# Cross attentions of a two-layer decoder: first two heads as units of their own, first turns and steps earlier, xT copied ahead of the root

**Profile.** The page is one execution under the profiler, slowest core; times in us unless marked ns, Lnnn a source line. Parts: engine busy times, 40 slices in busy tenths (PEclk is TensorE's granted clock), DMA queues, the critical chain, the costliest instruction groups (busy, mean ns, idle before and its releaser), DMA issues.

```text
span 192.4 us, 4047 instructions; the slowest of 8 cores (191.7 to 192.5 us)
## 1 busy us (share of the span) xinstructions
PE 167.7 (87%) x1505; PEld 99.7 (52%) x1522; DVE 118.5 (62%) x321; ACT 126.1 (66%) x221; POOL 81.6 (42%) x194
## 2 busy tenths in 40 slices
PE   7889889889988798999979996789867989999983
PEld 2466567567756554445448563334335544444552
DVE  5698887773346698785172657432756987832341
ACT  3276687458636739868539597996847388785560
POOL 8168888149892055235950002839500332210000
PEclk9999999999999999999999999999999999999999
DMA  4932000025995800000000000027300000000001
GB/s 63 278 120 14 0 8 4 6 82 120 227 212 118 249 17 0 3 0 3 3 2 3 0 0 0 0 85 131 34 0 3 2 2 0 3 3 3 0 0 34
DMA packets 7715, 8.82 MB, mean 46 GB/s; under 512 B 3465, under 2 KB 5705, under 8 KB 7689
## 3 DMA queue, kind: packets, MB, share of 16 engines
q1 hardware_dynamic: 6473, 5.88, 12.3%
q0 software_dynamic: 992, 2.36, 5.9%
q10 hardware_dynamic: 224, 0.26, 0.9%
HBM read 7.48 MB, written 0.98 MB: 44 GB/s over the span
## 4 chain that ended last, share of the span: by engine, by line
PE 60%; DVE 26%; ACT 9%; issue 4%; DVEq 0%
PE ps L689 12%; DVE mx L1482 9%; PE ps L643 6%; PE ps L616 5%; ACT probs L1184 4%; PE ps L491 3%; PE ps L1027 3%; PE ps L807 2%; PE ps L859 2%; PE ps L631 2%; PE ps L657 2%; PE ps L729 2%; PE ps L865 2%; PE ps L875 1%; PE ps L592 1%
## 5 line engine op out<-in xcount | busy, mean ns | idle before, releaser
L1184 ACT ACTIVATE probs<-ps 128x1024 f32<-128x1024 f32 (+3 forms) x51 | 45.6, 907 | 14.2 <-PE ps L667 8.3
L1482 DVE TENSOR_REDUCE mx<-ps 128x1 f32<-128x512 f32 x64 | 40.3, 684 | 8.5 <-PE ps L616 6.7
L491 PE MATMUL ps<-mask_qk,identb 128*128 128x512 bf16 x88 | 22.0, 379 | 0.4 <-issue 0.2
L616 PE MATMUL ps<-ks_c,qc 128*128 128x512 bf16 x56 | 19.9, 386 | 2.4 <-DVE mx L1482 2.0
L408 POOL CAST nat<-mx 128x4 bf16<-128x4 f32 x16 | 3.2, 202 | 43.2 <-DVE mx L1482 43.2
L689 PE MATMUL ps<-probs,v_c 128*32 128x256 f32 x256 | 19.2, 389 | 0.3
L643 PE MATMUL ps<-qc,ks_c 128*128 128x256 bf16 x128 | 19.3, 273 | 0.0
L1498 DVE RECIPROCAL rden<-ps 128x8 f32<-128x8 f32 x20 | 4.1, 205 | 23.6 <-PE ps L807 23.3
L643 PEld LDWEIGHTS ps<-qc,ks_c 128*128 128x128 bf16 x128 | 11.3, 98 | 5.1 <-issue 1.6
L491 PEld LDWEIGHTS ps<-mask_qk,identb 128*128 128x128 bf16 x93 | 9.2, 100 | 7.7 <-issue 0.4
L616 PEld LDWEIGHTS ps<-ks_c,qc 128*128 128x128 bf16 x64 | 5.8, 96 | 13.7 <-DVE mx L1482 9.3
(11 more groups left out here) (315 smaller groups left out, 379.7 us busy)
## 6 DMA issues: line engine op xcount, KB each, us to landing
chk<-ctx_all SPq DMA_DIRECT2D x1, 1344.0 KB, 18.1
ks_c<-parts_k_c POOLq DMA_DIRECT2D x8, 128.0 KB, 4.7
chk<-x_all SPq DMA_DIRECT2D x1, 1024.0 KB, 11.7
parts_k_c<-parts_ck POOLq DMA_DIRECT2D x2, 384.0 KB, 3.1
f2w<-w_f SPq DMA_DIRECT2D x1, 576.0 KB, 5.1
f1w<-w_f SPq DMA_DIRECT2D x1, 512.0 KB, 6.1
ks_c<-parts_k_c POOLq DMA_DIRECT2D x8, 64.0 KB, 6.8
rows<-bias_rows SPq DMA_DIRECT2D x1, 320.0 KB, 4.9
```

The source lines that it names most:

```text
L491: nc.tensor.matmul(bank(b), identb[:, :], mask_qk[:, :, :].rearrange("p a b -> p (a b)"), start=True, stop=True)
L616: return nc.tensor.matmul(o, pair_of(h)[base:base + n, qt * P:(qt + 1) * P], k_stack[k][base:base + n, h * SC:(h + 1) * SC], start=True, s ...
L1184: nc.scalar.activation(to, what_in, ACT.Exp, scale=SCALE, bias=eps_col[:, 2:3] if c.kind == "hyper" else 0.0).then_inc(A["exp"], 1)
L1482: return nc.vector.tensor_reduce(mx[:, f:f + 1], src, AX.X, ALU.max, negate=True)
```

**Old kernel.**

| what | value |
|---|---|
| time before, median of 3 runs | 195.05 us (194.84 to 197.24) |
| profiled execution, its own time | 194.32 us |
| span of its cores | 191.7 to 192.5 us |
| busy share of the span | PE 87%, DVE 62%, ACT 66%, POOL 42% |
| chain that ended last, by engine | PE 60%, DVE 26%, ACT 9%, issue 4% |
| costliest lines of that chain | PE L689 12%, DVE L1482 9%, PE L643 6%, PE L616 5% |
| granted TensorE clock of its cores | 0.991 to 1.0 |

**Task.**

```python
x = x + L0_attn(layernorm(x))                 # a0: differential causal attention
x = x + L0_xattn(layernorm(x), ctx_768)       # c0: cross attention (below)
x = x + L0_ffn(layernorm(x))                  # f1
x = x + L1_attn(layernorm(x))                 # a1: hyperbolic attention
x = x + L1_xattn(layernorm(x), ctx_768)       # c1: cross attention and its MLP
x = x + L1_ffn(layernorm(x))                  # f2

# cross attention of one element: x [256, 128], ctx [512, 96], 16 heads of 8
q = (x @ Wq + bq).reshape(B, Nq, 16, 8).transpose(0, 2, 1, 3)
k = (ctx @ Wk + bk).reshape(B, Nkv, 16, 8).transpose(0, 2, 1, 3)
v = (ctx @ Wv + bv).reshape(B, Nkv, 16, 8).transpose(0, 2, 1, 3)
attn = einsum('bhqd,bhkd->bhqk', q, k) * 8 ** -0.5
attn = softmax(clip(attn, -1e4, 1e4))         # c0 clips, c1 does not
x = einsum('bhqk,bhkd->bqhd', attn, v).reshape(B, Nq, 128) @ Wo + bo
```

**Modification.** The cross attentions get nine units in place of eight: head 0, head 1, and then pairs. The first two have half a pair's 128 rows each, so their maxima are turned into, and their steps read, 64 rows only. The keys of `turn_key` and `step_key` for the first four units are smaller: steps 0 to 5 stood at 9.5, 11.5, 13.5, 15.5, 17.5 and 19.5 fills and stand at 5.5, 8.5, 11.6, 13.6, 16.4 and 18.4; from step 6 on (21.5) they are the same. Turns stood at 7.4, 11.4, 15.4 and 19.4, and stand at 4.4, 6.4, 10.4, 14.8 and 19.4. The stacks of the first pair of heads have a bank and a copy of their own. `xT_act` comes before `norm_act` in c0 and c1, so ScalarE copies the transposed x before it takes the root of the variance. The fillers in `norm_pe` of c1 are 27 in place of 20, and those after the fills of c1 stop after 6 fills in place of 10. c0's copy of the sum of squares goes with unit 2 in place of unit 1.

```diff
--- before.py
+++ after.py
@@ -56,9 +56,9 @@
 
 
 WARM = dict(a0=12, a1=18, c1=6)
-STACK_BANK = (1, 2, 3, 0)
+STACKS = ((7, 0, 1), (1, 0, 1), (2, 0, 2), (3, 0, 2), (0, 0, 2))
 GRAMS = (0, 21, 4)
-NORM_WARM = dict(f1=5, a1=12, c1=20, f2=6)
+NORM_WARM = dict(f1=5, a1=12, c1=27, f2=6)
 TURN_WARM = dict(c0=2, f1=2, a1=4, c1=2, f2=2)
 TAIL_WARM = dict(c0=0, a1=2, c1=2)
 PIECE = 256
@@ -98,12 +98,12 @@
     c.ring = 2 * c.spg
     c.kv_heads = KVH if kind == "causal" else 16
     c.has_max = kind != "hyper"
-    c.units = dict(causal=4, cross=8, hyper=0)[kind]
+    c.units = dict(causal=4, cross=9, hyper=0)[kind]
     c.unit_heads = c.heads // max(c.units, 1)
     c.unit_cols = c.unit_heads * TILES
     c.unit_steps = c.unit_heads // c.hps
     c.unit_fills = 6 if kind == "causal" else 4
-    c.fills = c.units * c.unit_fills
+    c.fills = 2 * c.heads if kind == "cross" else c.units * c.unit_fills
     c.lead = 6 if kind == "causal" else 5.2
     c.turn_lag = 0.2 if kind == "cross" else 0.6
 
@@ -114,18 +114,32 @@
     return c
 
 
+def unit_heads(u):
+
+    return (u, u + 1) if u < 2 else (2 * u - 2, 2 * u)
+
+
+def unit_of(t):
+    return t if t < 2 else t // 2 + 1
+
+
 def step_key(c, t):
 
     if not c.has_max:
         return float(t)
+    if c.kind == "cross":
+        u = unit_of(t)
+        first, end = unit_heads(u)
+        return 2 * end + {0: 3.5, 1: 4.5, 2: 3.6, 3: 4.4}.get(u, c.lead + 0.3) + 2 * (t - first)
     u, i = divmod(t, c.unit_steps)
     return c.unit_fills * (u + 1) + c.lead + c.unit_fills * i / c.unit_steps + 0.3
 
 
 def turn_key(c, u):
 
-    last = c.kind == "cross" and u == c.units - 1
-    return c.unit_fills * (u + 1) + c.turn_at + (0.12 if last else 0)
+    if c.kind == "cross":
+        return 2 * unit_heads(u)[1] + {0: 2.4, 1: 2.4, 2: 2.4, 3: 2.8, c.units - 1: c.turn_at + 0.12}.get(u, c.turn_at)
+    return c.unit_fills * (u + 1) + c.turn_at
 
 
 def product_steps(c):
@@ -390,6 +404,10 @@
             last = c.kind == "cross" and g == c.groups - 1
             return bank(4 if last else 6)[:, (g % 2) * S:(g % 2 + 1) * S]
 
+        def unit_rows(u):
+
+            return slice(HALF * u, HALF * (u + 1)) if u < 2 else slice(0, P)
+
         def turn_bank(c, g):
 
             return 5 if c.kind == "cross" and g == c.groups - 1 else 7
@@ -399,12 +417,12 @@
 
         def maxima_at(u, part):
 
-            return nat[:, 0, 0:QH, STACK + part].rearrange("p (t h) -> p h t", t=TILES)[:, 2 * u:2 * u + 2, :]
+            return nat[:, 0, 0:QH, STACK + part].rearrange("p (t h) -> p h t", t=TILES)[:, slice(*unit_heads(u)), :]
 
         def split_pair_max(eng, op, A, c, u, count):
 
-            n = c.unit_cols
-            src, left = (x.rearrange("p (h t) -> p h t", t=TILES) for x in (mx[:, u * n:(u + 1) * n], m_rest[:, u % 2, 0:n]))
+            first, end = (TILES * h for h in unit_heads(u))
+            src, left = (x.rearrange("p (h t) -> p h t", t=TILES) for x in (mx[:, first:end], m_rest[:, u % 2, 0:end - first]))
             op.tensor_copy(maxima_at(u, 0), src).then_inc(A["m_split"], 1)
             eng.wait_ge(A["m_split"], 4 * count - 3)
             op.tensor_tensor(left, src, maxima_at(u, 0), ALU.subtract).then_inc(A["m_split"], 1)
@@ -597,14 +615,16 @@
                 J = query[k]
                 pe.wait_ge(J["h"], 3 * (r + 1))
                 pe.wait_ge(J["l"], r + 1)
-                for b, at in enumerate(STACK_BANK):
-                    for i in range(2):
+                pair = 0
+                for at, first, n in STACKS:
+                    for i in range(first, first + n):
                         for j in range(TILES):
-                            h = j * 16 + 4 * b + 2 * i
+                            h = j * 16 + 2 * (pair + i - first)
                             last = nc.tensor.matmul(bank(at)[:, i * S + j * P:i * S + (j + 1) * P],
                                                     nat[:, 0, h:h + 2, :].rearrange("p c s -> p (c s)"), identb[:, :],
                                                     start=True, stop=True)
                     last.then_inc(J["tp"], 1)
+                    pair += n
 
             def score_fill(k, f, n=STACK):
 
@@ -639,9 +659,10 @@
                 slot, q, kk = ps[:, 2 * (t % 2):2 * (t % 2) + 2, :], q_stack[k][:, :], k_stack[k][:, :]
                 if c.kind == "cross":
                     flat = slot.rearrange("p a n -> p (a n)")
+                    own = unit_rows(unit_of(t))
                     for kt in range(c.key_tiles):
-                        last = nc.tensor.matmul(flat[:, kt * S:(kt + 1) * S], kk[:, t * SC + kt * P:t * SC + (kt + 1) * P],
-                                                pair_of(t), start=True, stop=True)
+                        last = nc.tensor.matmul(flat[:, kt * S:(kt + 1) * S], kk[own, t * SC + kt * P:t * SC + (kt + 1) * P],
+                                                pair_of(t)[own, :], start=True, stop=True)
                     return last
                 if c.kind == "hyper":
                     for j in range(TILES):
@@ -718,12 +739,12 @@
                             pe.wait_ge(split_ck["hv"], 1)
                         if i >= 2:
                             pe.wait_ge(A["s_max"], f0 + i - 1)
-                        if c.kind == "cross" and i % 8 == 0:
-                            pe.wait_ge(query[k]["ev"], i // 8 + 1)
+                        if c.kind == "cross" and i in (0, 4, 8, 16, 24):
+                            pe.wait_ge(query[k]["ev"], (0, 4, 8, 16, 24).index(i) + 1)
                         score_fill(k, i, P if r == 0 else STACK).then_inc(A["s_mm"], 1)
                         if k == "c0" and r == 0:
                             grams_pe(GRAMS[0] + GRAMS[1] + GRAMS[2] * i, GRAMS[2])
-                        if k == "c1" and i < c.unit_fills + c.lead:
+                        if k == "c1" and i < 6:
 
                             for _ in range(3):
                                 nc.tensor.matmul(bank(6)[:, 0:S], identb[:, :], mask_qk[:, 0:2, :].rearrange("p a b -> p (a b)"),
@@ -741,10 +762,10 @@
                             pe.wait_ge(A["o_nrm"], turned)
                         max_turned += 1
                         if c.kind == "cross":
+                            first, end = unit_heads(i)
                             for j in range(TILES):
-                                h = j * 16 + 2 * i
-                                last = nc.tensor.matmul(bank(7)[:, S + j * P:S + (j + 1) * P],
-                                                        nat[:, 0, h:h + 2, :].rearrange("p c s -> p (c s)"), identb[:, :],
+                                last = nc.tensor.matmul(bank(7)[unit_rows(i), S + j * P:S + (j + 1) * P],
+                                                        nat[:, 0, j * 16 + first:j * 16 + end, :].rearrange("p c s -> p (c s)"), identb[:, :],
                                                         start=True, stop=True, skip_group_check=True)
                             last.then_inc(A["m_tp"], 1)
                             continue
@@ -755,9 +776,9 @@
                         if k == "a0" and i == 0:
                             pe.wait_ge(A["order_late"], 17 * (r + 1))
                         if c.kind == "cross" and i == 0:
-                            pe.wait_ge(query[k]["ev"], 4)
-                        if c.kind == "cross" and i % 2 == 0:
-                            pe.wait_ge(A["m_ev"], m0 + i // 2 + 1)
+                            pe.wait_ge(query[k]["ev"], len(STACKS))
+                        if c.kind == "cross" and i == unit_heads(unit_of(i))[0]:
+                            pe.wait_ge(A["m_ev"], m0 + unit_of(i) + 1)
                         if k == "a0" and i == 3 * c.unit_steps:
                             pe.wait_ge(A["m_ev"], u0 + c.units)
                             pe.wait_ge(ini["pick"], 2)
@@ -983,7 +1004,7 @@
                     pe.wait_ge(gen["ctx"], 16 * r)
                     nc.tensor.matmul(bank(4), w_ctx[:, 0:D], ctxT[:, :], start=True, stop=True).then_inc(gen["mm"], 1)
                     stacks_pe("c0", r)
-                    pe.wait_ge(query["c0"]["ev"], 4 * (r + 1))
+                    pe.wait_ge(query["c0"]["ev"], len(STACKS) * (r + 1))
                     pe.wait_ge(gen["k_in"], KEY_RUNS * r)
                     for f in range(c.fills):
                         if r > 1 or f:
@@ -1118,9 +1139,12 @@
                                          ACT.Copy).then_inc(J["h"], 1)
                 act.wait_ge(J["h"], 3 * r + 2)
                 nc.scalar.activation(o, slots(0, "q", 0).unsqueeze(2).broadcast_to([P, QH, 2, HD]), ACT.Copy).then_inc(J["h"], 1)
-                for b, at in enumerate(STACK_BANK):
-                    act.wait_ge(J["tp"], 4 * r + b + 1)
-                    nc.scalar.activation(qc[:, b * 512:(b + 1) * 512], bank(at), ACT.Copy).then_inc(J["ev"], 1)
+                pair = 0
+                for b, (at, first, n) in enumerate(STACKS):
```

(19 more changed lines are left out.)

**Outcome.** Run time went up by 0.65%.

The changed kernel takes 196.14 us (median of 20 runs, 195.74 to 199.05) against 195.05 us: ratio 1.0065, 95% interval 1.0038 to 1.0091. It is slower, by 1.1 us on the medians and 1.3 on the ratio; 194.0 us had been forecast. Some runs fall in a slower state of the chip (201.76 and 206.33 us among the 20 of the kernel before); the medians hold them, the ratios do not. Its profiled execution has a span of 193.3 to 194.2 us, against 191.7 to 192.5 before.

What follows compares the result with a forecast made beforehand. Each cross attention was bounded by a chain of small operations, then DVE's row maxima, then a full PE. Gains of 0.8 (xT copy), 0.2 (early steps) and 0.1 (clock) summed to 1.1 us, so 194.0 us, range 192.7 to 195.0.

Steps and rivals of the forecast that it cites:

- early steps: Cross attentions: starting the full-PE stretch sooner leaves perhaps 0.3 us; counted against waits and late fills, 0.1 gained in each.
- The copy of xT: Front of each cross attention: copying xT ahead of the root starts it 0.4 us sooner, 0.8 us in all.
- The first pair's own stack copy: Before each attention's first fill: a separate copy for the first pair gives nothing, as PE builds all stacks first.
- The clock: Before the second cross attention: seven more fillers cover PE's idle time, after which the clock was 0.50; gives about 0.1 us.
- The step that failed: Cross attentions: 18 maxima still take 11.14 us, so early steps only fill PE; gain against waits nets 0.1 us each.
- The strongest way to end slower: Cross attentions: early steps wait for their maxima in order and hold up fills, 0.9 us each, for 195.8 us.

**Why the prediction was wrong.**

The prediction added up 0.8 us for a copy that starts sooner, 0.2 for early steps and 0.1 for the clock, and priced nothing else. A fill is the matmul that feeds one row maximum on VectorE, a step the scores of one head, a turn the transpose that brings a unit's maxima to the steps.

**The copy of xT: right.** The prediction counted 0.4 us in each attention for a copy ahead of the root. Measured on the mean of the cores, the projection starts 0.91 us after x is ready, where it started at 1.34 in both attentions.

**The first pair's own stack copy: wrong by 0.27 us in each attention.** The prediction said that it gives nothing, as TensorE builds all stacks before its first fill. It does, but the first fill had also waited for ScalarE's copy of two pairs, 0.60 us long; the copy of one pair takes 0.38. From the projection to the first fill it was 4.75 us in c0 and is 4.48.

**The clock: right.** Ahead of c1's stacks TensorE had stood idle for 1.62 us (core 1), and the granted clock then was 0.50 (1.2 GHz) on five cores and 1.00 (2.4 GHz) on three; why on five only is not shown. On those three the first fill came 6.08 us after x was ready, as in c0, and on the five 6.19 to 6.28, which puts the cost of the low clock at 0.09 us on the mean of the eight. With seven more filler matmuls in the idle time, 0.41 us of it was left and all eight cores were at 1.00; the six other profiles with these fillers show 1.00 there on every core too.

In all, the fronts gained 1.48 us where 0.9 had been counted (0.85 the copy, 0.54 the stack copy, 0.09 the clock). The front parts alone made the kernel 193.33 us, 0.9919 of the time before (0.9866 to 0.9973), which is more than was forecast for the whole change.

**The step that failed: the attentions.** The prediction held that the row maxima would keep their pace, 18 in 11.14 us, so that early steps could only fill TensorE's idle time, and that waits and gain would come out 0.1 us ahead in each attention. Instead the attentions are 1.53 and 1.20 us longer. TensorE had little idle time between the early fills. In c0 of the kernel before it issued a fill and the four small matmuls of the sum of squares every 0.60 us, and its weight load waited 0.15 us for VectorE; in c1 three fillers stood behind each of these fills. A step takes about 0.5 us in front of the next fill. In c0 on core 5 VectorE stands idle for 0.46, 0.28, 0.62 and 0.25 us in front of four groups among the first 22 maxima, and step 6, which comes behind the fill that waits for maximum 19 (counted from 0), starts 15.35 us after the first fill in place of 13.80. From step 6 on the list is the same as before, and step 6 to the end of the attention takes 18.4 us in c0 and 18.0 in c1, with either kernel, so what is lost by then stays lost.

The strongest way to end slower had been named, steps that wait for their maxima and hold up fills, with 0.9 us in each attention. The size fits the 0.97 and 0.95 us that the early steps cost; but the range ended at 195.0 us and left this rival out, and its mechanism was half of what happened, as the first of the gaps, one of the largest, comes from a step that hardly waited. That its 195.8 us lies near the measured 196.14 is in part luck: it kept the 0.2 us of gain that it rules out, had no price for the ninth unit (0.80 too low) and none for the stack copy (0.54 too high).

**The main cause: steps 0 to 5 at their early places, 0.97 and 0.95 us.** With the ninth unit and all of the front kept, and only the steps and all turns but the first back at their old places, the two attentions took 32.81 and 32.31 us against 33.78 and 33.26, and the kernel 194.76 us against 196.14 (the kernel before took 194.92 and 195.05 beside them). Both groups of steps do it.

- Steps 0 to 3 early alone, with their turns, cost 0.73 and 0.71 us. The first gap of the maxima, 0.46 us on core 5, stands behind step 0, which waited 0.15 us at most and then took 0.53 us of TensorE's time in front of a fill. The next, 0.28 us, stands behind a turn that waited 0.20 us for GpSimd's split and a step that waited 0.17 for ScalarE's copy.
- Steps 4 and 5 early alone cost 0.72 and 0.72. The first products come with step 4 and need four exponentials: TensorE waited 0.46 us for them and left VectorE idle for 1.17. Behind early steps 0 to 3, as in the changed kernel, this wait is gone, and steps 4 and 5 add only 0.24 us in each attention. What is left there is their own time ahead of fills, and that three fills stand between steps 5 and 6 in place of two; the last of them waited 0.46 us for a maximum.

No run took the sum of squares and the fillers out from behind the early fills, so whether the early steps would have fitted into that room stays open.

"PSUM — Partial Sum Buffer" in the Trainium skill, section "Engine vs sequencer instructions", says that matmuls start and complete in program order. The trace agrees: no fill overtook a turn or a product that waited.

**The second cause: the ninth unit, 0.56 and 0.24 us.** The prediction gave it no price. It brings one more turn with its split and copy, and turns and steps of 64 rows or columns. With all steps at their old places, nine units in place of eight cost 0.80 us in the two attentions; this includes whatever the missing fillers behind four of c1's fills and the later copy of the sum of squares in c0 gave or cost. Most of it is the turns. The new turn, between the fifth and the sixth fill, put the next maximum 0.25 us back in c1, which is all that c1 lost, and 0.17 in c0; the second turn made it 0.34 in c0, still ahead of the first step. Only c0's other 0.22 us comes behind steps of 64 rows. Such a step takes 0.86 us from fill to fill against 0.66 with 128 rows. The Trainium skill, "TensorEngine Tiling (Array Packing)", section "Key Properties", states that a change of tiling mode drains TensorE; that fits the 0.09 us more ahead of such a step and 0.11 more behind it, though no run here tells a drain from another reason for them.

The sum on the means of the cores: fronts -1.48, ninth unit +0.80, early steps +1.92, together +1.24 us; the medians of the runs differ by 1.09. The profiled spans differ by 1.62, and the rest of that is 0.39 us in stretches that the change left alone or did not lengthen.

**What to carry to other kernels.**

Before work is moved into another engine's idle time, look at how much of it there is at the new place, at what the in-order engine has to wait for there, and at who waits for the entry behind it: here a VectorE that set the pace needed the next fill every 0.6 us, the small matmuls had taken most of that time on TensorE, and a step of 0.5 us in front of a fill left VectorE idle for 0.46 though the step itself hardly waited. An entry that does wait (a turn, a step, a product behind exponentials) should stand where its input is long ready. And price the parts of a change one by one: here the front parts were worth 1.7 us, and the others gave back 2.8.

**What the runs showed of the hardware.**

- Four score matmuls over 64 rows take as long as over 128 (0.61 and 0.60 us), and each passage between the two shapes cost about 0.1 us on TensorE (0.23 us from fill to step 0 and 0.43 from step 0 to fill with 128 rows, 0.32 and 0.54 with 64).
- A granted clock of 0.50 over 3.41 us ahead of c1's stacks moved the first fill back by 0.11 to 0.20 us on five cores; the three at 1.00 had it at the same distance from x as in c0.
- Two small turns directly behind each other cost 0.56 us of TensorE and 0.90 us of VectorE, since this program has each turn wait for ScalarE's copy of the one before. Three fills between them removed 0.65 us from c0 and 0.46 from c1 (33.46 to 32.81, 32.77 to 32.31).
